# The load of U issued from ScalarE's queue, in a fused graph-mixing kernel on eight cores

## The chip, the cores and the metric

One Trainium2 chip, all 8 cores, one graph of the batch on each core; the cores run the same program on their own data and exchange nothing. The metric is device time in microseconds of the slowest core.

## The reference, cut to what matters

For each of 8 graphs there are x (2048 nodes x 64 channels) and a dense float32 adjacency matrix adj (2048 x 2048). U (2048 x 16) is shared.

```python
h = jnp.maximum(_layernorm(x), 0.0)
Ws = 0.5 * (adj + jnp.swapaxes(adj, -1, -2))
A = jax.nn.sigmoid(U @ U.T)
K = Ws * A
deg = jnp.maximum(K.sum(-1), 1e-12); d = rsqrt(deg)
x = x + w_scale * (K * d[:, None] * d[None, :]) @ h
h = jnp.maximum(_layernorm(x), 0.0)
for l in range(3):
    y = einsum('ji,jd->id', adj, h @ W[l]) + b[l] + h
    h = relu(layernorm(y) * gamma[l] + beta[l])
x = x + h
```

(`_layernorm` has eps 1e-5 and no weights; the einsum contracts over the source node j.)

## The kernel before, in words

A core holds the graph in tiles of 128 nodes, 16 block rows of 128 x 2048. Two large tensors lie in on-chip memory: `adjacency` (Wt) and `k_upper` (Kt), the upper triangle of block tiles of K. For each block row the host lays out the part of adj to the right of the diagonal tile and, transposed, the part below it. SyncE loads both (`load_row`, L330 to L339): the raw upper part to `adjacency` (L337), the diagonal tile and the transposed lower part to `k_upper` (L339), row after row, each row in one or two pieces of columns. The sum, times the gate, is made in `k_upper`. The lower tiles of `adjacency` hold the gates meanwhile and then the turned tiles of K; from L354 on SyncE loads the raw lower blocks over them for the three layers, each behind a wait for TensorE.

SyncE's queue is the only one that carries loads. Its order is written out by hand: U into `u_in` (L341), x into `x_residual` (L342), the 16 upper block rows (L343 to L345, 53 transfers with no wait in between), the constants (L346 to L352), the lower blocks (L354 to L366), and at the end the three stores of the result. `u_in` is a piece of the `adjacency` tensor that is not needed for adjacency until later.

Before the first product there is a start-up chain. VectorE clears some small tiles (L873 to L877; `eps_made`, the semaphore behind L874, releases ScalarE), waits for U (`u_loaded`) and splits it into three bfloat16 parts (L883, L887), lays them side by side (L890 to L894) together with ScalarE (`left_copies`, L576 to L579), and TensorE turns the result (`turn_factor`, L496 to L501) so that one bfloat16 matmul per unit (L387) gives U U^T with the precision of float32. ScalarE begins with a wait for `eps_made` (L586) and a small Sigmoid at L587, ahead of which its table is loaded. VectorE then works through a string of letters, `VECTOR_ORDER`, that begins "xRyaRwammaamm": x sums x over channels (L903, waits for `x_in`), R copies a half of the turned U out (L898), y centres x (L907), a adds the raw upper part of a unit to the transposed one (L683, waits for that piece's transfers), w adds the turned diagonal tile (L688), m multiplies with the gate (L699). TensorE and ScalarE have strings of their own (`TENSOR_ORDER`, `SCALAR_ORDER`). In TensorE's, w is the transpose of a row's diagonal tile (`turn_diagonal`, L390 to L396, the instruction is at L395); it waits for the first piece of that block row. In ScalarE's, L is `left_copies`, U copies the left turned factor, q squares x, s is the Sigmoid of a unit (L533), e moves a turned tile, d scales a node's features (L570).

After the upper rows comes TensorE's contraction (L423, L426), the residual and layer norm, and the three layers (L466), which are TensorE work almost alone.

The two engines' code at the place of the change:

```python
            sp.dma_start(u_in, U.rearrange("p (t r) -> p t r", t=T)).then_inc(u_loaded, 16)
            sp.dma_start(xr[:, :], x).then_inc(x_in, 16)
...
            act.wait_ge(eps_made, 1)
            nc.scalar.activation(root_set, eps[:, 0:1], ACT.Sigmoid)
            for kind, i in in_order(SCALAR_ORDER):
```

Of the kernel before, what the change touches and what calls it, by code (L numbers as in the profile page):

```python
# [27 lines left out]
def lower_pieces(N):  # L28

    T = N // P  # L30
    return [(m, p * N // 2, min((m + 1) * P, (p + 1) * N // 2)) for p in range(2) for m in range(p * T // 2, T)]


def beside_diagonal(m, lo):

    return max(lo, (m + 1) * P)


def adjacency_mixer(nc, x, upper, lower, U, w_scale, W, bias, gamma, beta, out):
# [5 lines left out]
    T = U.shape[1] // U_RANK  # L45
# [37 lines left out]
    def row_at(m):  # L83
        return (T * m - m * (m - 1) // 2) * P
# [11 lines left out]
    for m in range(0, T, 2):  # L96
        TURN_NEEDS.append((UNITS.index((m, (m + 1) // TC)), [(m + 1, m, 1)]))
        for c in range((m + 1) // TC, NC):
            to = range(max(m + 2, TC * c), TC * (c + 1))
            for n in to[::2]:  # L100
                TURN_NEEDS.append((UNITS.index((m + 1, c)), [(n, m, 2), (n + 1, m, 2)]))
    TURNS = [turn for _, turn in sorted(TURN_NEEDS, key=lambda turn: (turn[0], turn[1][0][0]))]


    OVER_SCRATCH = min(f for f, turn in enumerate(TURNS) for to, first, k in turn if to >= T - 4 and first + k > TC)

    def turns_needed(n):
        return 1 + max((f for f, turn in enumerate(TURNS) if n in [to for to, _, _ in turn]), default=-1)
# [32 lines left out]
    with ctx:  # L141
# [3 lines left out]
        def sem(name):  # L145
            return ctx.enter_context(nc.semaphore(name))
# [37 lines left out]
        def early(row, w, last=0):  # L184

            end = row * P - last
            return Wt[:, row, end - w:end]

        UW = T * R
        u_in = early(T - 3, UW).rearrange("p (t r) -> p t r", t=T)  # L190
# [63 lines left out]
        def nodes_of(ap, n):  # L254

            p, k0, k1 = PARTS[n]
            return half(ap, p).rearrange("p (a k) -> p a k", a=2)[:, :, k0 * C:k1 * C]
# [5 lines left out]
        u_loaded = sem("u_loaded")  # L263
        x_in = sem("x_in")
        w_in = [[sem(f"row_in_{m}_{q}") for q in range(sum(row == m for row, _, _ in UPPER))] for m in range(T)]
        lower_in = [[sem(f"lower_in_{m}_{p}") for p in range(2)] for m in range(T)]
        const_in = sem("const_in")
# [55 lines left out]
        @block.sync  # L323
        def _(sp):
            def rows_of(src, at, w):
                return src[at:at + P * w].rearrange("(p w) -> p w", w=w)

            LOWER = lower_pieces(N)

            def load_row(m, q):  # L330

                i = [j for j, piece in enumerate(UPPER) if piece[0] == m][q]
                lo, hi = UPPER[i][1:]
                src = sum(P * (2 * b - beside_diagonal(row, a) - a) for row, a, b in UPPER[:i])
                beside = beside_diagonal(m, lo)
                if beside < hi:
                    sp.dma_start(Wt[:, m, beside:hi], rows_of(upper, src, hi - beside)).then_inc(w_in[m][q], 16)  # L337
                at = row_at(m) - m * P
                sp.dma_start(Kt[:, at + lo:at + hi], rows_of(upper, src + P * (hi - beside), hi - lo)).then_inc(w_in[m][q], 16)  # L339

            sp.dma_start(u_in, U.rearrange("p (t r) -> p t r", t=T)).then_inc(u_loaded, 16)  # L341
            sp.dma_start(xr[:, :], x).then_inc(x_in, 16)  # L342
            for m in range(T):  # L343
                for q in range(len(w_in[m])):
                    load_row(m, q)  # L345
            sp.wait_ge(wl_zeroed, 1)  # L346
            for q in range(2):
                sp.dma_start(wl[q * C:(q + 1) * C, :, q * C:(q + 1) * C],
                             W.rearrange("d (l e) -> d l e", l=L)).then_inc(const_in, 16)
            for rows_sb, src in ((bs, bias), (gs, gamma), (be, beta)):  # L350
                sp.dma_start(rows_sb[:, :, :], src.partition_broadcast(P)).then_inc(const_in, 16)
            sp.dma_start(ws[:, :], w_scale.partition_broadcast(P)).then_inc(const_in, 16)  # L352

            def load_lower(m, p):  # L354

                lo, hi = p * N // 2, min((m + 1) * P, (p + 1) * N // 2)
                if m < T - 1:
                    sp.wait_ge(contracted[p], m + 1)
                else:
                    sp.wait_ge(acc_done, p + 1)  # L360
                src = sum(P * (b - a) for _, a, b in LOWER[:LOWER.index((m, lo, hi))])
                sp.dma_start(Wt[:, m, lo:hi], rows_of(lower, src, hi - lo)).then_inc(lower_in[m][p], 16)

            for p in range(2):
                for m in range(p * HT, T):
                    load_lower(m, p)  # L366
            for r, n in enumerate(range(2 * L, len(PARTS))):
                sp.wait_ge(result, r + 1)
                sp.dma_start(nodes_of(out, n), nodes_of(xr, n)).then_inc(out_stored, 16)
            sp.wait_ge(out_stored, 16 * 3)  # L370
# [155 lines left out]
        def _(act):  # L526
# [56 lines left out]
                nc.scalar.activation(ul[:, q * N // 2:(q + 1) * N // 2], u_banks[0][q], ACT.Copy).then_inc(u_ready[0], 1)  # L583


            act.wait_ge(eps_made, 1)  # L586
            nc.scalar.activation(root_set, eps[:, 0:1], ACT.Sigmoid)  # L587
            for kind, i in in_order(SCALAR_ORDER):
# [423 lines left out]
```

## Time and profile before

| | us |
|---|---|
| median of 2 runs | 176.04 (175.42 and 176.66) |
| the profiled execution, its own time | 175.48 |
| its span, slowest core (0) | 173.5 |
| spans of the eight cores | 171.9 to 173.5 |
| TensorE busy | 155.0 (89% of the span) |
| VectorE busy | 105.8 (61%) |
| ScalarE busy | 66.9 (39%) |
| DMA | 27.47 MB, mean 158 GB/s over the span |

The span goes from the first to the last instruction of one core; the execution's own time is a little more. All rows below are of that one profiled execution. A row of a timeline gives the start, the busy time, the engine and line, what is written from what, and in square brackets the idle time ahead with what ended it. In a chain each piece is followed back to what released it. SPq stands for SyncE's DMA issues.

### The profile page before, as it was taken

What the parts mean: (1) busy time and instruction counts of PE and PEld (TensorE: products, weight loads), DVE (VectorE), ACT (ScalarE), POOL (GpSimd) and SP (SyncE); (2) the same over time, 40 slices, a digit from 0 to 9 for tenths busy, and PEclk for the clock granted to TensorE, in tenths of its full rate; (3) what the DMA queues carried; (4) which work ended last, traced back from release to release, by engine and by line L of the source; (5) the groups of instructions that cost most, each with busy time, mean ns of one, the idle gap of its engine ahead of it and who ended that gap; (6) DMA issues with size and microseconds to landing.
All of it is one profiled execution on the core that took longest, in us unless ns stands there. A gap on an engine that the chain in (4) does not pass through costs nothing.

```text
span 173.5 us, 3311 instructions; the slowest of 8 cores (171.9 to 173.5 us)
## 1 busy us (share of the span) xinstructions
PE 155.0 (89%) x912; PEld 72.0 (41%) x912; DVE 105.8 (61%) x367; ACT 66.9 (39%) x227; POOL 15.9 (9%) x25
## 2 busy tenths in 40 slices
PE   0477989999989999999999999999999999999940
PEld 0442634454544553443333433433343435357620
DVE  3699899889998977086520274482046268504754
ACT  3368889989948736612200121100002120012120
POOL 2000011111115425500000000000000000000000
PEclk9997599999999999999999999999999999999998
DMA  6799999999999939999992000000000000000021
GB/s 74 230 326 324 316 318 334 311 329 312 270 308 329 265 99 339 337 326 347 282 327 94 0 4 0 0 0 0 0 4 2 0 0 4 0 0 0 4 91 30
DMA packets 13073, 27.47 MB, mean 158 GB/s; under 512 B 1920, under 2 KB 6016, under 8 KB 13056
## 3 DMA queue, kind: packets, MB, share of 16 engines
q1 hardware_dynamic: 13056, 27.27, 50.5%
q8 instruction: 8, 0.13, 0.3%
q14 instruction: 9, 0.07, 0.1%
HBM read 26.74 MB, written 0.52 MB: 157 GB/s over the span
## 4 chain that ended last, share of the span: by engine, by line
PE 58%; SPq 25%; DMA 7%; DVE 3%; issue 3%; ACT 2%; DVEq 0%; ACTq 0%
PE acc L466 43%; SPq L339 14%; SPq L337 10%; DMA k_upper<-upper 7%; PE acc L423 5%; PE gates L466 4%; PE turned L448 3%; PE acc L426 1%; ACT adjacency L543 1%; DVE x_residual L754 1%; PE turned L406 1%; PE turned L445 1%; ACT product_out L551 1%; DVE k_upper L851 1%; PE gates L395 1%
## 5 line engine op out<-in xcount | busy, mean ns | idle before, releaser
L466 PE MATMUL acc<-adjacency,k_upper 128*64 128x512 f32 (+1 forms) x384 | 76.9, 557 | 0.4 <-DVE k_upper L772 0.4
L466 PEld LDWEIGHTS acc<-adjacency,k_upper 128*64 128x64 f32 x384 | 27.3, 137 | 45.6 <-issue 43.6
L699 DVE SCALAR_TENSOR_TENSOR k_upper<-k_upper,adjacency 128x512 f32<-128x512 f32 (+3 forms) x40 | 23.8, 609 | 1.9 <-DVE k_upper L683 1.1
L543 ACT ACTIVATE adjacency<-turned 128x256 f32<-128x256 f32 (+1 forms) x64 | 23.3, 386 | 3.1 <-PE turned L406 3.1
L426 PE MATMUL acc<-k_upper,degree_h 128*64 128x512 f32 (+3 forms) x80 | 22.9, 544 | 0.1
L793 DVE SCALAR_TENSOR_TENSOR k_upper<-turned,k_upper 128x64 f32<-128x64 f32 x32 | 4.9, 221 | 28.2 <-PE turned L448 28.2
L533 ACT ACTIVATE adjacency<-gates 128x512 f32<-128x512 f32 (+3 forms) x40 | 20.7, 545 | 3.1 <-PE gates L387 3.1
L683 DVE TENSOR_TENSOR k_upper<-k_upper,adjacency 128x512 f32<-128x512 f32 (+3 forms) x36 | 21.0, 599 | 0.6 <-DMA k_upper<-upper 0.5
L551 ACT ACTIVATE product_out<-acc 128x512 f32<-128x512 f32 (+1 forms) x8 | 4.5, 568 | 43.0 <-PE acc L466 42.6
L406 PE MATMUL turned<-ident,k_upper 128*128 128x128 f32 x120 | 19.1, 292 | 0.3 <-ACT adjacency L543 0.3
L423 PE MATMUL acc<-adjacency,degree_h 128*64 128x512 f32 (+3 forms) x72 | 18.9, 531 | 0.2 <-ACT degree_h L570 0.2
L387 PE MATMUL gates<-u_right,u_left 128*128 128x512 bf16 (+3 forms) x40 | 14.9, 397 | 2.4 <-ACT adjacency L533 2.3
L406 PEld LDWEIGHTS turned<-ident,k_upper 128*128 128x128 f32 x120 | 14.4, 149 | 5.7 <-issue 4.9
L651 POOL TENSOR_TENSOR node_scale<-degree_times_variance,minus_half 128x1 f32<-128x1 f32 x16 | 11.4, 714 | 54.7 <-DVE degree_times_variance L714 51.2
L543 ACT ACTIVATION_READ_ACCUMULATOR adjacency<-turned 128x1 f32 x64 | 14.3, 224 | 0.0
L556 ACT ACTIVATE gates<-k_upper 128x512 f32<-128x512 f32 (+1 forms) x6 | 3.4, 566 | 20.6 <-DVE k_upper L830 16.6
L423 PEld LDWEIGHTS acc<-adjacency,degree_h 128*64 128x64 f32 x72 | 5.7, 136 | 8.6 <-issue 8.1
L426 PEld LDWEIGHTS acc<-k_upper,degree_h 128*64 128x64 f32 x80 | 6.7, 135 | 4.9 <-issue 4.2
L387 PEld LDWEIGHTS gates<-u_right,u_left 128*128 128x128 bf16 x40 | 4.1, 104 | 10.7 <-issue 10.1
L500 PE MATMUL turned<-ident_bf,adjacency 128*128 128x128 bf16 x16 | 1.9, 308 | 6.8 <-DVE adjacency L892 6.8
L570 ACT ACTIVATE degree_h<-degree_h,node_scale 128x64 f32<-128x64 f32 x16 | 5.7, 353 | 5.3 <-POOL node_scale L651 5.3
L466 PE MATMUL gates<-adjacency,k_upper 128*64 128x256 f32 x64 | 7.2, 379 | 0.0
(79 smaller groups left out, 121.3 us busy)
## 6 DMA issues: line engine op xcount, KB each, us to landing
adjacency<-lower SPq DMA_DIRECT2D x10, 512.0 KB, 10.9
k_upper<-upper SPq DMA_DIRECT2D x9, 512.0 KB, 15.4
adjacency<-upper SPq DMA_DIRECT2D x8, 512.0 KB, 14.5
k_upper<-upper SPq DMA_DIRECT2D x7, 256.0 KB, 14.3
adjacency<-upper SPq DMA_DIRECT2D x5, 256.0 KB, 12.2
adjacency<-lower SPq DMA_DIRECT2D x2, 448.0 KB, 10.7
adjacency<-lower SPq DMA_DIRECT2D x2, 384.0 KB, 11.2
adjacency<-lower SPq DMA_DIRECT2D x2, 320.0 KB, 10.7
```

The costliest lines, as they stand in the source:

```text
L337: sp.dma_start(Wt[:, m, beside:hi], rows_of(upper, src, hi - beside)).then_inc(w_in[m][q], 16)
L339: sp.dma_start(Kt[:, at + lo:at + hi], rows_of(upper, src + P * (hi - beside), hi - lo)).then_inc(w_in[m][q], 16)
L387: nc.tensor.matmul(gates[:, u % GATES, 0:unit_cols(m, c)], ul[:, m * P:(m + 1) * P], ur[:, n0:n0 + unit_cols(m, c)], start=True, stop=True ...
L406: t = nc.tensor.transpose(turned[:, f % TURNED, at:at + P], Kt[:, tile_at(m, n):tile_at(m, n) + P], ident[:, :])
L423: m = nc.tensor.matmul(acc[o:o + C, p, 0:lower], lhs, Wt[:, s, c * CH:c * CH + lower], start=False, stop=(s == T - 1), skip_group_check=True)
L426: m = nc.tensor.matmul(acc[o:o + C, p, lower:CH], lhs, Kt[:, unit_at(s, c):unit_at(s, c) + CH - lower], start=(s == 0), stop=(s == T - 1), ...
L466: m = nc.tensor.matmul(acc_of(n)[a * C:(a + 1) * C, :], h[l][:, j * C:(j + 1) * C], Wt[:, j, c * CH + k0 * P:c * CH + k1 * P], start=(j == ...
L533: nc.scalar.activation(gate_place(m, c), by_tile(gates[:, u % GATES, 0:unit_cols(m, c)]), ACT.Sigmoid).then_inc(gated, 1)
L543: copy = nc.scalar.activation(Wt[:, n, first * P:(first + k) * P], turned[:, f % TURNED, at:at + k * P], ACT.Copy, accum_out=rows[:, n, NC ...
L651: nc.gpsimd.tensor_tensor(scale[:, n:n + 1], deg_var[:, n:n + 1], expo[:, 0:1], ALU.pow).then_inc(scale_made, 1)
L683: nc.vector.tensor_tensor(Kt[:, at:at + n], Kt[:, at:at + n], Wt[:, m, lo:lo + n], ALU.add).then_inc(summed, 1)
L699: nc.vector.scalar_tensor_tensor(out=mine, in0=mine, scalar=1.0, in1=gate_place(m, c), op0=ALU.mult, op1=ALU.mult, accum_out=rows[:, m, c: ...
```

## The change

One DMA issue moves from the head of SyncE's program to the head of ScalarE's, ahead of its wait for the epsilon column. The data, the destination and the semaphore stay. SyncE's first transfer is then x and its second the first piece of block row 0; U goes by ScalarE's own queue.

```diff
-            sp.dma_start(u_in, U.rearrange("p (t r) -> p t r", t=T)).then_inc(u_loaded, 16)
             sp.dma_start(xr[:, :], x).then_inc(x_in, 16)
             for m in range(T):
                 for q in range(len(w_in[m])):
...
 
+            act.dma_start(u_in, U.rearrange("p (t r) -> p t r", t=T)).then_inc(u_loaded, 16)
             act.wait_ge(eps_made, 1)
             nc.scalar.activation(root_set, eps[:, 0:1], ACT.Sigmoid)
             for kind, i in in_order(SCALAR_ORDER):
```

## Rows read from the trace of the kernel before

**Rows 1.** Spans and mean granted clock of four of the eight cores.

```profile
core 0: 173.5 us, clock 0.976
...
core 2: 171.9 us, clock 0.975
core 3: 173.1 us, clock 0.976
core 4: 173.3 us, clock 0.988
```

**Rows 2.** Chain that ended last, core 0, in order of time: start, us, what.

```profile
47.05 11.58 DMA k_upper<-upper
...
58.87 0.30 PE gates L395
```

**Rows 3.** The same chain on cores 2, 3 and 4 (two rows).

```profile
16.70 0.45 PE gates L395
...
17.92 0.45 PE gates L395
...
5.38 12.59 DMA k_upper<-upper
...
18.22 0.45 PE gates L395
```

**Rows 4.** Stretches of core 0: us, busy of PE, PEld, DVE, ACT, POOL; PEclk, DMA share, GB/s.

```profile
2.00:3.00 1.00, 0.00 (x0) 0.00 (x0) 0.20 (x1) 0.80 (x2) 0.12 (x1) 1.00 0.38 131
3.00:6.00 3.00, 0.00 (x0) 0.00 (x0) 1.94 (x6) 0.21 (x1) 0.00 (x0) 1.00 0.97 116
6.00:7.00 1.00, 0.22 (x3) 0.25 (x4) 0.83 (x4) 1.00 (x2) 0.00 (x0) 1.00 0.96 317
```

**Rows 5.** The same columns, core 2.

```profile
2.00:5.00 3.00, 0.00 (x0) 0.00 (x0) 1.26 (x5) 0.80 (x2) 0.12 (x1) 1.00 0.96 229
5.00:7.00 2.00, 0.14 (x2) 0.17 (x3) 1.79 (x7) 1.13 (x2) 0.00 (x0) 1.00 0.88 209
```

**Rows 6.** The same columns, core 4.

```profile
2.00:3.00 1.00, 0.00 (x0) 0.00 (x0) 0.21 (x1) 0.81 (x2) 0.13 (x1) 1.00 0.54 131
3.00:6.00 3.00, 0.00 (x0) 0.00 (x0) 1.98 (x6) 0.26 (x1) 0.00 (x0) 1.00 0.98 134
6.00:7.00 1.00, 0.28 (x4) 0.31 (x5) 0.78 (x4) 1.00 (x2) 0.00 (x0) 1.00 0.93 324
```

**Rows 7.** DMA issues, core 0: what, engine, count, KB each, us from issue to landing.

```profile
x_residual<-x SPq DMA_DIRECT2D x1, 512.0 KB, 6.5
...
adjacency<-U SPq DMA_DIRECT2D x1, 128.0 KB, 2.4
```

**Rows 8.** Timeline of core 0: start, us, engine, line, what [idle before <-releaser].

```profile
1.06 0.39 SPq L341 DMA_DIRECT2D adjacency<-U  x1
...
1.31 1.28 ACT L587 ACT_TABLE_LOAD   x1 [1.31 <-DVE ln_eps_col L874]
...
1.51 0.42 SPq L342 DMA_DIRECT2D x_residual<-x  x1
...
3.55 0.29 DVE L883 CAST adjacency<-adjacency 128x256 bf16<-128x256 f32 x1 [1.34 <-DMA adjacency<-U]
...
5.79 1.57 ACT L579 ACTIVATE adjacency<-adjacency 128x768 bf16<-128x768 bf16 x2 [2.98 <-DVE adjacency L883]
...
8.07 1.22 DVE L903 TENSOR_REDUCE x_mean<-x_residual 128x16 f32<-128x1024 f32 x1 [1.24 <-DMA x_residual<-x]
...
16.80 0.45 PE L395 MATMUL gates<-ident,k_upper 128*128 128x128 f32 x1 [0.40 <-DMA k_upper<-upper]
```

**Rows 9.** Timeline of core 4: its first instruction that reads U.

```profile
3.50 0.29 DVE L883 CAST adjacency<-adjacency 128x256 bf16<-128x256 f32 x1 [1.29 <-DMA adjacency<-U]
```

**Rows 10.** Waits of VectorE on core 4, 4 to 19 us: total, times, longest.

```profile
DVE k_upper L683 <- DMA k_upper<-upper: 1.9, 2, 1.1
DVE x_mean L903 <- DMA x_residual<-x: 0.6, 1, 0.6
```

## The prediction, made before the changed kernel was run

> **What bounds the kernel now.** I read the view of the cores first, then the chain that ended last on each core, then the start of the program by stretches, landings and timeline, then VectorE's waits. The measured time is that of the slowest core. The profiled execution took 175.48 us for a span of 173.5 us, so 1.98 us lie around the span; the median of the two runs shown is 176.04 us, 0.56 us above the profiled one. The cores span 171.9 to 173.5 us [rows 1], and each computes the same program on data of its own, so the question is what makes a core one of 173 and not one of 172.
>
> The chain answers that. On cores 2, 3 and 4 it goes back to one transfer: the first piece of block row 1 (448 KB into the upper triangle of K), which the transpose of that row's diagonal tile waits for. On core 4 the transfer is issued at 5.38 us and has landed 12.59 us later, and the transpose starts at 18.22 us [rows 3]. The same transpose starts at 16.70 us on core 2 and 17.92 us on core 3 [rows 3]. Take it from the spans [rows 1]: 171.9 - 16.70 = 155.2, 173.1 - 17.92 = 155.2, 173.3 - 18.22 = 155.1. So on these cores the work after row 1's landing takes 155.1 to 155.2 us whatever the moment, and the landing sets the end. On core 0, the slowest, the chain goes back to a later transfer of the same queue: a piece of an upper row issued at 47.05 us that lands 11.58 us later, ahead of a transpose at 58.87 us [rows 2]; 173.5 - 58.87 = 114.6 us follow. Either way the stream of U, x and upper rows on SyncE's queue is what the end depends on, by how early it gets going, and TensorE's own work from there on.
>
> The start of that stream is ragged. On core 0 the 16 DMA engines move 131 GB/s from 2 to 3 us at a busy share of 0.38, which is 131 KB, just the 128 KB of U, then 116 GB/s over 3 us and only from 6 us on 317 GB/s [rows 4]. Core 2 has 229 GB/s from 2 to 5 us and 209 from 5 to 7 [rows 5]. By 7 us core 2 has moved 3 x 229 + 2 x 209 = 1,105 KB and core 4 131 + 3 x 134 + 324 = 857 KB [rows 5, 6]. The difference of 248 KB at some 320 GB/s is 0.8 us, half of the 1.5 us by which row 1's transpose stands earlier on core 2.
>
> **The change part by part.** First, what SyncE loses: the issue of U, from 1.06 us to the next issue at 1.51 us, 0.45 us [rows 8]. Every later issue of SyncE may stand up to 0.45 us earlier. Its other side is zero: the bytes ahead of row 1 stay the same, U's among them, and where the DMA engines are already full a shift of the issues moves nothing (U's 131 KB are some 0.41 us at 320 GB/s, and these still run before row 1 is in). The engines are not full at the start: a share of 0.38 from 2 to 3 us [rows 4]. So part of the 0.45 us is real. I take 0.3 us, nearer to the full value, because the idle share of that microsecond is 0.62 and 0.62 x 0.45 = 0.28. On core 0 the last upper row moves by the same 0.3 us: no wait of SyncE's queue stands between.
>
> Here a page bears on the price. The Trainium skill, "DMA: Bandwidth & Descriptors", section "Issuing engines are not separate DMA queues", says that transfers issued on several engines run on the same 16 DMA engines, and that only the issuer's time is saved. By that rule the gain is at most SyncE's issue time, which is the term above; no row here shows two queues at once.
>
> Second, what ScalarE gains: one DMA issue ahead of its wait for the epsilon column. No issue of ScalarE is in the trace; the nearest row is SyncE's, 0.39 us [rows 8], and from below it is 0. ScalarE now starts its table load at 1.31 us [rows 8], so with the issue in front it starts at about 1.5 us and ends at 2.8, the small Sigmoid behind it at about 3.0. Its next instruction, the copies of U's first part, starts at 5.79 us, after 2.98 us of idle time [rows 8]. The issue is hidden there 2.7 us deep; uncovered it would cost 0.2 to 0.4 us. Nothing else is queued behind it: ScalarE waits for no space, as no other transfer is on its queue.
>
> Third, U's own landing. U is issued at the same moment as before, 1.06 us, but x now leaves SyncE at that moment too, where it used to be 0.45 us behind and behind U on the same queue. U lands in 2.4 us and x in 6.5 us [rows 7]. So U can land unchanged, at 3.5 us, or at the other end as late as x, 1.51 + 6.5 = 8.0 us on core 0, a delay d of 0 to 4.5 us. What waits for U is VectorE's splitting of it, from 3.55 us on core 0 and 3.50 on core 4 [rows 8, 9], some 3.3 us of work, behind which x's sum, the turned U and the first gates are queued. Before the delay reaches row 1 it has to use up VectorE's waits: 1.24 us for x on core 0 [rows 8], and on core 4 0.6 us for x and 1.9 us for rows 0 and 1 together, 2.5 us in all [rows 10]. ScalarE and TensorE follow VectorE there. For the forecast I take d near 1 us: U has a queue of its own, its 128 KB are a quarter of x's 512 KB, and with the engines shared evenly both get 128 KB through after 262 KB, one U later than now: at the poor rate after 3 us, 116 GB/s [rows 4], these 131 KB are 1.1 us. A d of 1 us lies inside 2.5 us on core 4 and inside 1.24 us on core 0, so its price is zero there.
>
> The sum: 173.5 - 0.3 = 173.2 us of span, 175.2 us with the 1.98 us around it, and against the median of the runs 176.04 - 0.3 = 175.7 us.
>
> **The rivals.** *U is late (slower than before).* What would do it: the DMA engines take U and x in turns by packets. x has 128 rows of 4 KB and U 128 of 1 KB, so packet for packet U is through only when all of x nearly is, after 655 KB. On core 4 131 + 402 = 533 KB are moved by 6 us and the rest at 324 GB/s takes 0.4 us [rows 4, 6]: U lands at 6.4 us, d = 2.9. On core 0 it is 6.6 us (131 + 348 + 317 per us), d = 3.0. On core 4 VectorE has 2.5 us of waits, so 0.4 us are left over, and as the far end d = 3.9 (x's landing, 7.4 us, is 0.6 us after VectorE is ready at 6.8) leaves 1.4 us. I take 0.6 us: 173.9 us of span on core 4. Core 0 starts row 1's transpose at 16.80 us [rows 8], so after it there are 173.5 - 16.80 - 155.1 = 1.6 us of slack, which take up all but 0.2 us of its 3.0 - 1.2 = 1.8 us. Against the median this is 176.04 + 0.6 = 176.6 us. It decides from d = 2.5 us. For it speaks the poor rate between 3 and 6 us; against it, that SyncE's first issues still need time to get going, so that U may be well into its transfer before x competes.
>
> The Trainium skill, the same page, section "Queues, rings and completion order", states that each DMA engine goes round-robin between the queues with work, a packet at a time. By that rule it would be this rival, as far as both rings hold packets at once; no row here has a second queue of loads.
>
> *The start of the stream becomes that of core 2 everywhere.* If the poor stretch from 3 to 6 us comes at a fixed time, then 0.45 us more of running ahead of it may bring the slow cores to core 2's 1,105 KB, worth 0.8 us, and at most the 1.5 us between the transposes. I take 1.0 us: 175.0 us against the median. Core 0's late transfer speaks against the full value.
>
> *Nothing moves.* The bytes are the same and the poor stretch absorbs the 0.45 us: 176.0 us.
>
> *It does not do what it says.* If ScalarE's issue came only after the table load, at 2.6 us, U would be 1.5 us later, still inside core 4's 2.5 us, but 0.3 us over core 0's 1.24 us, where the later slack of 1.6 us takes it: the end stays within 0.1 us of the forecast. I count it with the forecast.
>
> **How the numbers follow.** Forecast (0.3 us gained) 0.42; U late 0.25; nothing moves 0.20; start like core 2's 0.13. The forecast is 175.7 us. Low end: the full 1.0 us, with 0.3 us more towards the 1.5 us bound, 174.7; high end: U late with the far end of 1.4 us, 177.4 us. In between lie the runs shown, 175.42 to 176.66 us, whose scatter of 1.2 us exceeds the forecast's 0.3. Two per cent, about what a measurement of this kernel can tell from no change, are 3.5 us. No case reaches that: the largest gain is 1.5 us and the largest loss 2.0 (d = 4.5 on a core with 2.5 us of waits). For causes outside these cases I leave 0.02 on the fast and 0.03 on the slow side.
>
> **What would show it.** In the changed profile: SyncE's first issue is x at about 1.06 us and the upper rows 0.45 us earlier each; ScalarE's table load starts at 1.5 us; VectorE's first cast of U stands between 3.5 and 5 us; row 1's transpose 0.3 us earlier on the cores that wait for it, with 155.1 us after it as before. The forecast is wrong if U's cast comes after 6 us and VectorE no longer waits for x or for row 1's transfer (then U's chain is the bound), or if span less transpose is no longer 155 us.

## The result, and the profile after

The changed kernel takes 177.32 us (median of 11 runs, 176.99 to 178.12) against 175.69 us for the kernel before (median of 10, 175.1 to 176.66): a ratio of 1.0097, 95% interval 1.0072 to 1.0122. It is slower by 1.6 us. The forecast was 0.3 us faster; the time lies just inside the stated range of 174.7 to 177.4 us, on the other side of no change.

The view of the cores, after, answers to [rows 1]:

```profile
core 0: 172.3 us, clock 0.981
core 1: 175.2 us, clock 0.987
core 2: 171.9 us, clock 0.991
core 3: 175.6 us, clock 0.973
core 4: 173.0 us, clock 0.987
core 5: 174.7 us, clock 0.990
core 6: 175.9 us, clock 0.985
core 7: 173.6 us, clock 0.972
```

The cores were within 1.6 us of each other; now they are 4.0 us apart, and core 2 is as fast as before, at 171.9 us. The clock is much as before, 0.972 to 0.991. The timeline of core 6, now the slowest, answers to [rows 8]:

```profile
1.06 0.39 SPq L341 DMA_DIRECT2D x_residual<-x  x1
1.07 0.40 ACTq L585 DMA_DIRECT2D adjacency<-U  x1
...
1.56 1.28 ACT L587 ACT_TABLE_LOAD   x1 [1.56 <-DVE ln_eps_col L874]
...
2.85 0.20 ACT L587 ACTIVATE root<-ln_eps_col 128x1 f32<-128x1 f32 x1
...
8.80 0.29 DVE L883 CAST adjacency<-adjacency 128x256 bf16<-128x256 f32 x1 [6.60 <-DMA adjacency<-U]
...
11.04 1.58 ACT L578 ACTIVATE adjacency<-adjacency 128x768 bf16<-128x768 bf16 x2 [7.99 <-DVE adjacency L883]
...
20.17 0.30 PE L394 MATMUL gates<-ident,k_upper 128*128 128x128 f32 x1
```

SyncE's first issue is x and ScalarE's is U, a hundredth of a microsecond apart. ScalarE's issue of 0.40 us moves its table load from 1.31 to 1.56 us, and 7.99 us of idle time follow the little Sigmoid. VectorE sits for 6.60 us until U is there and casts at 8.80 us instead of 3.92 (core 6 before); the copies that follow the split, and at 20.17 us row 1's transpose, come later by the same chain. The transfer of row 1 that the transpose waited for before has been there since 18.0 us. The landings after (core 6, then core 2) answer to [rows 7]:

```profile
x_residual<-x SPq DMA_DIRECT2D x1, 512.0 KB, 7.5
...
adjacency<-U ACTq DMA_DIRECT2D x1, 128.0 KB, 7.6
...
x_residual<-x SPq DMA_DIRECT2D x1, 512.0 KB, 4.0
...
adjacency<-U ACTq DMA_DIRECT2D x1, 128.0 KB, 4.1
```

U, which took 2.0 to 2.8 us on the eight cores before, now lands 0.1 to 0.2 us after x, four times its size, on both cores. The chain that ended last begins with it, on core 6 and on core 2, where before it went back to an upper row of SyncE's queue (core 2 in [rows 3]):

```profile
1.07 7.64 DMA adjacency<-U
...
1.07 4.13 DMA adjacency<-U
```

That is so on all eight cores. The stretches of core 6 (columns as in [rows 4]) and the list of queues, after:

```profile
2.00:3.00 1.00, 0.00 (x0) 0.00 (x0) 0.20 (x1) 0.99 (x2) 0.13 (x1) 1.00 0.46 74
3.00:7.00 4.00, 0.00 (x0) 0.00 (x0) 0.00 (x0) 0.05 (x1) 0.00 (x0) 1.00 0.99 208
7.00:9.00 2.00, 0.00 (x0) 0.00 (x0) 0.20 (x1) 0.00 (x0) 0.00 (x0) 1.00 0.99 290
```

```profile
q1 hardware_dynamic: 12912, 27.14, 51.0%
q10 hardware_dynamic: 144, 0.13, 0.5%
```

The new queue q10 is U's: 128 packets of data and 16 more, 0.13 MB. By U's landing at 8.7 us this core has moved about 1,380 KB, ten times U.

Per core, from the two traces (us from the core's first instruction): the start of VectorE's first cast of U, the start of row 1's transpose, and the span.

| core | cast before | cast after | transpose before | after | span before | after | span less cast, after |
|---|---|---|---|---|---|---|---|
| 0 | 3.55 | 5.61 | 16.80 | 16.81 | 173.5 | 172.3 | 166.7 |
| 1 | 3.47 | 8.12 | 17.02 | 19.64 | 173.0 | 175.2 | 167.1 |
| 2 | 3.63 | 5.29 | 16.70 | 16.49 | 171.9 | 171.9 | 166.6 |
| 3 | 3.96 | 8.54 | 17.92 | 20.00 | 173.1 | 175.6 | 167.1 |
| 4 | 3.50 | 6.08 | 18.22 | 17.61 | 173.3 | 173.0 | 166.9 |
| 5 | 3.16 | 8.12 | 17.12 | 19.32 | 172.2 | 174.7 | 166.6 |
| 6 | 3.92 | 8.80 | 16.29 | 20.17 | 172.0 | 175.9 | 167.1 |
| 7 | 4.00 | 6.54 | 17.60 | 18.00 | 172.7 | 173.6 | 167.1 |

The last column is the one to look at: with the change, span less cast is 166.6 to 167.1 us on every core, while before it ran from 168.1 to some 170 us. U has taken the place of row 1's transfer as what sets the end. From cast to row 1's transpose are 11.2 to 11.5 us, and 155.4 to 155.7 us follow. Before, 155.1 or 155.2 us followed on five of the six cores whose chain goes back to row 1's landing (2, 3, 4, 5 and 7), and 155.7 us on the sixth, core 6.

### The profile page after: what moved, and what is told of

It is laid out like the page before. It is cut to its first block, busy times and chain, and to the rows that moved or that the text cites. A ratio compares the mean times of both kernels' runs of the same rounds, so it can differ in the third digit from the quotient of the medians.

```text
span 175.9 us, 3311 instructions; the slowest of 8 cores (171.9 to 175.9 us)
## 1 busy us (share of the span) xinstructions
PE 152.8 (87%) x912; PEld 71.6 (41%) x912; DVE 105.2 (60%) x367; ACT 66.9 (38%) x227; POOL 16.1 (9%) x25
## 4 chain that ended last, share of the span: by engine, by line
PE 77%; ACT 7%; DVE 6%; DMA 4%; issue 4%; DVEq 0%; POOL 0%; ACTq 0%; POOLq 0%
PE acc L465 42%; PE turned L405 8%; PE acc L425 7%; PE acc L422 6%; DMA adjacency<-U 4%; PE gates L465 4%; PE gates L386 4%; PE turned L447 3%; ACT adjacency L532 2%; ACT adjacency L542 2%; PE turned L499 1%; PE gates L394 1%; DVE x_residual L754 1%; PE turned L444 1%; ACT u_left L582 1%
## 5 line engine op out<-in xcount | busy, mean ns | idle before, releaser
L405 PE MATMUL turned<-ident,k_upper 128*128 128x128 f32 x120 | 18.6, 287 | 1.5 <-DVE k_upper L699 1.1
L386 PE MATMUL gates<-u_right,u_left 128*128 128x512 bf16 (+3 forms) x40 | 14.2, 376 | 2.0 <-ACT adjacency L532 1.8
```

Of the source, the lines that this page charges most:

```text
L386: nc.tensor.matmul(gates[:, u % GATES, 0:unit_cols(m, c)], ul[:, m * P:(m + 1) * P], ur[:, n0:n0 + unit_cols(m, c)], start=True, stop=True ...
L405: t = nc.tensor.transpose(turned[:, f % TURNED, at:at + P], Kt[:, tile_at(m, n):tile_at(m, n) + P], ident[:, :])
```

## The experiments

Theory T: two transfers that start together on two queues share the 16 DMA engines in turns, U, first in line before, lands with its big neighbour, and the lateness of its chain is the whole price. The rivals name the queue, the traffic or x itself. Every ratio is to the kernel before on the same chip; that kernel's own median was 174.66 us beside the first four, 175.37 beside the next four, 174.97 beside the last two. The microseconds in the expectations were written against 175.69, so it is the ratios that can be compared.

**U alone at the head, still on ScalarE's queue (e1).**

```diff
+            sp.wait_ge(ident_made, 2)
             sp.dma_start(xr[:, :], x).then_inc(x_in, 16)
```

> U stays on ScalarE's queue, but SyncE waits for the identity (made by 1.76 us before), so x is issued at about 1.8 us, 0.75 us behind U. Theory T (the DMA engines take the two queues' packets in turns, so U lands with whatever it starts beside): U is alone at first and lands 2.1 to 3.2 us after its issue, and the time is back at the kernel before's, 175.3 to 176.2 us. Rival R1 (ScalarE's queue is slow in itself): U still takes 4 to 7.6 us, and the time stays at 177.0 to 177.6 us.

Landings and timeline of its core 5:

```profile
x_residual<-x SPq DMA_DIRECT2D x1, 512.0 KB, 6.0
...
adjacency<-U ACTq DMA_DIRECT2D x1, 128.0 KB, 2.0
...
1.07 0.38 ACTq L586 DMA_DIRECT2D adjacency<-U  x1
...
1.85 0.39 SPq L342 DMA_DIRECT2D x_residual<-x  x1
...
3.18 0.29 DVE L884 CAST adjacency<-adjacency 128x256 bf16<-128x256 f32 x1 [0.98 <-DMA adjacency<-U]
```

x is issued at 1.85 us, and U lands in 1.9 to 2.3 us on all cores, a little sooner than T said. Ratio 1.0002 (0.998 to 1.0025). ScalarE's queue carries U as quickly as SyncE's did; R1 falls. It also shows that x issued 0.34 us later than in the kernel before costs nothing that can be measured.

**x in smaller packets (e2).**

```diff
-            sp.dma_start(xr[:, :], x).then_inc(x_in, 16)
+            for k in range(0, T * C, T * C // 4):
+                sp.dma_start(xr[:, k:k + T * C // 4], x[:, k:k + T * C // 4]).then_inc(x_in, 16)
...
-                dve.wait_ge(x_in, 16)
+                dve.wait_ge(x_in, 16 * 4)
```

> U on ScalarE's queue at once, x on SyncE's as four transfers of 256 columns, so that x's packets are 1 KB as U's are. Theory T: packet for packet U is through after 256 KB and not after 640, landing 3.0 to 4.5 us after its issue, and the time is 175.3 to 176.5 us. Rival R1 (slow queue) and rival R2 (the queues share by bytes, or U's completion waits for all that is ahead): U lands as late as in the changed kernel, 4.1 to 7.6 us, and the time stays at 177.0 to 177.6 us.

Core 1's landings:

```profile
x_residual<-x SPq DMA_DIRECT2D x4, 128.0 KB, 3.5
adjacency<-U ACTq DMA_DIRECT2D x1, 128.0 KB, 3.6
```

U lands in 2.8 to 3.6 us, its issue unchanged beside x's, and the ratio is 1.003 (1.0005 to 1.0055). About two thirds of the loss are gone with the same bytes on the same two queues. The four issues also take 1.4 us more of SyncE, and x's first transfer is smaller as well as its packets. The next run asks whether it was only that; the one with U in 4 KB packets, further down, leaves x as it is.

**x in packets of 2 KB (e8).**

> As e2_x_in_1kb, with x in two transfers of 512 columns, packets of 2 KB. Theory T: U is through after 384 KB, between e2 (2.8 to 3.6 us from its issue) and the changed kernel (4.1 to 7.6 us): 3.2 to 5.2 us, ratio 1.002 to 1.007. Rival R2 (what helped in e2 was only that x's first transfer was smaller or its issues later): U lands as in e2, after 2.8 to 3.6 us, ratio at most 1.003.

```diff
-            sp.dma_start(xr[:, :], x).then_inc(x_in, 16)
+            for k in range(0, T * C, T * C // 2):
+                sp.dma_start(xr[:, k:k + T * C // 2], x[:, k:k + T * C // 2]).then_inc(x_in, 16)
...
-                dve.wait_ge(x_in, 16)
+                dve.wait_ge(x_in, 16 * 2)
```

Core 0's landings, the first half of x with U, and then the second half, issued at 1.5 us:

```profile
x_residual<-x SPq DMA_DIRECT2D x1, 256.0 KB, 4.4
adjacency<-U ACTq DMA_DIRECT2D x1, 128.0 KB, 6.1
...
x_residual<-x SPq DMA_DIRECT2D x1, 256.0 KB, 6.1
```

U lands after 4.0 to 6.7 us, on four cores later than the 5.2 us that one packet for one gave; on core 0 1.7 us behind the first half of x and 0.45 us ahead of the second. Ratio 1.0046 (1.0029 to 1.0063), inside T's. R2, which had U land as in e2, falls by the landings. These go by size in order: 2.8 to 3.6 us, 4.0 to 6.7 and, with x's 4 KB, 4.1 to 7.6 (the last two overlap for the most part); so do the ratios, 1.003, 1.0046 and 1.0097, of which the first two are not apart by their intervals. Turns of one packet against one are refuted as well. And the size of x's first transfer doubled along with its packets from e2 to e8, so these two runs do not say which of the two counts.

**The other way round (e3).**

```diff
-            sp.dma_start(xr[:, :], x).then_inc(x_in, 16)
+            sp.dma_start(u_in, U.rearrange("p (t r) -> p t r", t=T)).then_inc(u_loaded, 16)
...
-            act.dma_start(u_in, U.rearrange("p (t r) -> p t r", t=T)).then_inc(u_loaded, 16)
+            act.dma_start(xr[:, :], x).then_inc(x_in, 16)
```

> U first on SyncE's queue, x issued by ScalarE in the same moment. Theory T: it is the same meeting of the two, U lands with x after 4 to 7.6 us, time 176.9 to 177.8 us. Rival R1: now x is on the slow queue and U is not; U lands 2.0 to 2.8 us after its issue, time near 175.7 us.

Core 0's landings:

```profile
x_residual<-x ACTq DMA_DIRECT2D x1, 512.0 KB, 7.6
adjacency<-U SPq DMA_DIRECT2D x1, 128.0 KB, 7.8
```

U is back on SyncE's queue, at its head, and lands 0.1 to 0.2 us after x all the same, in 4.3 to 7.8 us. Ratio 1.0100 (1.0056 to 1.0144). It is the meeting of the two, not the queue that U is on.

**Something else beside it (e4).**

```diff
+            load_row(0, 0)
             sp.dma_start(xr[:, :], x).then_inc(x_in, 16)
             for m in range(T):
-                for q in range(len(w_in[m])):
+                for q in range(0 if m else 1, len(w_in[m])):
```

> U on ScalarE's queue at once, SyncE begins with block row 0's first piece (packets of 3.5 and 4 KB) and x comes third. Theory T: U is late behind row 0's first transfer of 448 KB as it was behind x, landing 3.8 to 7.3 us after its issue, time 176.8 to 178 us (x late as well). Rival R3 (it is x, its source or its address, that holds U up): U lands 2.0 to 3.0 us after its issue and the time is at most 176.2 us.

U takes 3.6 to 6.9 us, and the ratio is 1.0119 (1.0081 to 1.0156). R3 falls: x is nothing special, block row 0 holds U up as well. x is later too (6.8 to 9.0 us from its issue); whether that adds to the loss can't be told, as the two intervals overlap.

**Lateness alone (e5).**

```diff
             dve.wait_ge(u_loaded, 16)
+            dve.wait_ge(x_in, 16)
```

(in the kernel before)

> The kernel before with one wait more: VectorE's first cast of U waits for x as well, so it starts with x's landing, at 6 to 8.1 us, while all loads stay on SyncE's queue in the old order. Theory T says that the lateness of U's chain is the whole price of the change: on every core span less the start of the cast comes to 166.6 to 167.3 us once the cast is later than 5.5 us, and the ratio to the kernel before is 1.004 to 1.012. Rival R4 (the price is in the two queues' traffic, not in U's lateness): ratio 0.999 to 1.002, and span less cast stays at 168 us or more.

Two rows of the timeline of its core 3:

```profile
7.83 0.29 DVE L884 CAST adjacency<-adjacency 128x256 bf16<-128x256 f32 x1 [5.63 <-DMA x_residual<-x]
...
19.36 0.30 PE L395 MATMUL gates<-ident,k_upper 128*128 128x128 f32 x1
```

All loads are as before, U lands in 2.2 to 3.3 us and is left lying until x is there; the casts start at 6.33 to 7.83 us. Span less cast is 166.6 to 167.1 us on all cores, the changed kernel's figure to the tenth, and from 7.83 to 19.36 us are the 11.5 us to row 1's transpose. Ratio 1.0067 (1.0049 to 1.0085). R4 falls: a price of the second queue's traffic itself does not show. The ratio is below the changed kernel's as the latest cast is, 7.83 against 8.80 us.

**The gain side alone (e6).**

```diff
-            act.dma_start(u_in, U.rearrange("p (t r) -> p t r", t=T)).then_inc(u_loaded, 16)
...
+            nc.vector.memset(u_in, 0.1).then_inc(u_loaded, 16)
             dve.wait_ge(u_loaded, 16)
```

> Leaves out the load of U: VectorE fills its place with 0.1, so the gates are constants. SyncE begins with x as in the changed kernel, and U neither competes nor is late. This is the gain side of the change alone, and 128 KB fewer. The forecast's first term (0.3 us, 0 to 0.45) with the missing bytes' 0.4 us: ratio 0.995 to 0.999 and row 1's first transfer 0.3 to 0.9 us earlier. Rival R5 (the queue's start gives nothing back): ratio 0.9995 to 1.002.

Row 1's first transfer lands at 15.6 to 16.2 us, where it was 16.1 to 18.0, which is 0.7 us earlier at the median of the cores (16.2 against 16.8). The ratio is 0.9983 (0.9965 to 1.0002): 0.3 us, with an interval from 0.6 us to nothing, so that R5 is not excluded. Where the rest went, the chain of core 1 shows, the slowest of this kernel:

```profile
28.71 16.37 DMA k_upper<-upper
```

It goes back to an upper row issued at 28.71 us, as core 0's went back to a late one before [rows 2]. An earlier row 1 gives way to the bound of the later rows. Even with U for nothing there are some 0.3 us to have, and by the interval no more than 0.6.

**How much lead U needs (e7).**

```diff
+            sp.wait_ge(eps_made, 1)
             sp.dma_start(xr[:, :], x).then_inc(x_in, 16)
```

> As e1_x_waits, but SyncE waits only for the epsilon column (made at 1.23 us), so x is issued some 0.25 to 0.3 us behind U instead of 0.8. Theory T with a lead that counts from the first packets: U lands 2.1 to 3.5 us after its issue, ratio 0.998 to 1.003. Rival R6 (U needs the whole 0.45 us lead of before or more, else it is as late as x): U lands after 4 us or more on several cores, ratio 1.005 to 1.012.

Core 0's landings, the slowest U of the eight:

```profile
x_residual<-x SPq DMA_DIRECT2D x1, 512.0 KB, 6.3
adjacency<-U ACTq DMA_DIRECT2D x1, 128.0 KB, 3.1
```

x is issued at 1.32 us, 0.26 us behind U, and U lands in 2.1 to 3.1 us. Ratio 0.9988 (0.9968 to 1.0009). A quarter of a microsecond undoes the loss; R6 falls.

**The same bytes of U in fewer packets (e9).**

```diff
-            act.dma_start(u_in, U.rearrange("p (t r) -> p t r", t=T)).then_inc(u_loaded, 16)
+            act.dma_start(Wt[0:P // 4, T - 5, 0:4 * UW], U.rearrange("(a b) c -> a (b c)", b=4)).then_inc(u_loaded, 16)
...
-            dve.wait_ge(u_loaded, 16)
+            nc.vector.memset(u_in, 0.1).then_inc(u_loaded, 1)
+            dve.wait_ge(u_loaded, 17)
```

> The changed kernel with U read as 32 packets of 4 KB in place of 128 of 1 KB, to a place that nothing reads; U's own place is filled with 0.1 by VectorE, so the gates are constants, and the cast still waits for the transfer's semaphore. The bytes are the same, the packets a quarter. Theory T (the queues take turns by packets, some one to three of SyncE's for one of U's): U needs a quarter of the turns and lands 2.0 to 3.4 us after its issue; ratio 0.997 to 1.003. Rival R2 (turns by bytes, or whole transfers in turn): U lands after 4.1 us or more, as in the changed kernel; ratio 1.005 to 1.012.

Core 3's landings:

```profile
x_residual<-x SPq DMA_DIRECT2D x1, 512.0 KB, 5.4
adjacency<-U ACTq DMA_DIRECT2D x1, 128.0 KB, 4.9
```

The ratio is T's, 1.0005 (0.9982 to 1.0027), and the landing is neither's: 3.7 to 4.9 us, later than T's 3.4 and mostly at the early end of R2's. U is now 0.2 to 1.6 us ahead of x instead of 0.1 to 0.2 behind, and some 685 to 905 KB have been moved when it lands, against 933 to 1,376 KB in the changed kernel, 789 to 1,117 KB in e8 and 355 to 568 KB in e2 (186 to 478 KB before). So it matters how U itself is cut up, with x the same one transfer, and whole transfers in strict turn are out, but no simple count of turns gives these figures. U's 32 rows also go to 32 partitions instead of 128 and to another place, and no run parts that from the number of packets. That U's packets and x's decide how long U takes is therefore likely and not shown; that U's lateness comes from starting beside a large transfer, and is the price, does not hang on it.

**x behind row 1 (e10).** Row 1's landing bound most cores before, so the next run, again an edit of the kernel before, gets x's bytes out of its way.

```diff
+            for q in range(len(w_in[0])):
+                load_row(0, q)
+            load_row(1, 0)
             sp.dma_start(xr[:, :], x).then_inc(x_in, 16)
-            for m in range(T):
-                for q in range(len(w_in[m])):
+            for m in range(1, T):
+                for q in range(0 if m > 1 else 1, len(w_in[m])):
...
-    VECTOR_ORDER = ("xRyaRwammaammawsmamvbaammsawammbamamwsaambmamawmsbamamaamwsbmaammsbawmaaammwsbmaammaswba"
+    VECTOR_ORDER = ("RaRwammaammawsmxaymvbaammsawammbamamwsaambmamawmsbamamaamwsbmaammsbawmaaammwsbmaammaswba"
...
-    SCALAR_ORDER = ("LLUqssssesssssssUssessdesessesesdsseseedsesseedsesseesdesseedssesesdeseeedeseedeedsedsee"
+    SCALAR_ORDER = ("LLUssssesssssqssUssessdesessesesdsseseedsesseedsesseesdesseedssesesdeseeedeseedeedsedsee"
```

> The kernel before with x loaded behind block row 1's first piece, and VectorE's sum and centring of x and ScalarE's squares moved to where x has landed. U leads alone on SyncE's queue. If the landing of row 1's first transfer (1.6 us of x's bytes ahead of it) sets the end, as span less transpose = 155.1 us says, ratio 0.991 to 0.997. If the later transfers (core 0's chain at 58.9 us) or the work between take over, ratio 0.998 to 1.004.

Both expectations miss: the ratio is 1.0105 (1.0071 to 1.0139). Its core 0, a wait of TensorE up to 60 us and row 1's transpose:

```profile
PE gates L390 <- ACT adjacency L536: 5.6, 7, 3.9
...
15.10 0.45 PE L398 MATMUL gates<-ident,k_upper 128*128 128x128 f32 x1
```

The transpose does come 1.7 us earlier (15.10 against 16.80 us), but 159.0 us follow instead of 156.7. VectorE centres x only from 18.5 to 19.7 us, ScalarE's squares stand in its fixed order and wait 3.6 us for that, and the gates queued behind them keep TensorE waiting for up to 3.9 us. The order written here wastes what the landing gave; whether a better one would keep it was not tried.

## Why the prediction was wrong

The mechanism that won stands in it as the first rival, at a chance of 0.25 and a price of 0.6 us. That the time is inside the stated range is luck. The range was built on a median of 176.04 us from two runs, and ten runs of the kernel before have 175.69; the loss itself, 1.6 us, is more than the 1.4 us that the range allowed for.

*What bounds the kernel.* Right: row 1's landing and the later upper rows did set the end before, with 155.1 us behind the one. E6 moves the first and runs into the second.

*SyncE's 0.45 us.* The term is small, as forecast, but its size is not confirmed. E6 gives 0.3 us (from 0.6 faster to nothing) with U's bytes gone too, and these alone were put at 0.4 us. In the changed kernel row 1's transfer lands 1.1 and 0.8 us earlier than before on cores 0 and 2 (15.5 and 15.6 us), but 2.0 us later on core 6, and 0.1 us earlier at the median of the cores. One step of the term has a gap. It carried the 0.3 us through to the last upper rows, as no wait of SyncE's queue stands between. In the kernel before, two pieces of the chain of core 0 are

```profile
3.39 0.79 SPq L339
...
11.74 3.96 SPq L339
```

An issue that took 0.39 us at the head takes 0.79 us and then up to 3.96 us, with no wait in the code. So from 3.4 us on something holds SyncE's issues back, most likely the transfers ahead of them, and a start 0.45 us earlier need not reach the later rows.

*ScalarE's issue.* Right: 0.40 us, hidden by idle time on all cores.

*U's landing: the step that failed.* The text took a delay of near 1 us, from an even share of bytes (both get 128 KB through after 262 KB), and so put its price at nothing. The delay was 1.7 to 5.0 us. Some 933 to 1,376 KB had been moved when U landed, so the other queue got far more than half of the engines while both had work. The rows ahead of the prediction could not give the share, but they had no ground for the even one either; the bounds written there, 0 to 4.5 us, were what the rows gave, and the sizes of the packets, the only thing at hand that could pick a value between them, spoke for the upper end, not for the one chosen.

*The rival's price.* It counted one packet for one, 655 KB, a d of 2.9 to 3.0 us, and took 0.6 us. Two terms were short. The delay went up to 5.0 us, past 4.5. And the slack was taken from core 4, 2.5 us, while the time is that of the slowest of eight: with 11.2 to 11.5 us from cast to transpose, core 4 really had 3.2 to 3.5 us of slack (18.22 - 3.50 - 11.2 to 11.5) but core 6 only 0.9 to 1.2 us (16.29 - 3.92 - 11.2 to 11.5), and core 6 got U last of all, 4.9 us later than before. Its span rose by 3.9 us, those 4.9 us less 1.0. These are two single executions, and the one after is above its kernel's median, 177.83 against 177.32 us.

*Turns by packets.* The Trainium skill, "DMA: Bandwidth & Descriptors", section "Queues, rings and completion order", says that each DMA engine goes round the queues with work a packet at a time, a packet being a bundle of typically 9 to 17 descriptors. The runs agree in direction: U is late beside a large transfer on another queue, and e2 and e9 bring it in earlier. The rival took each row of 1 or 4 KB as one packet, as the profile counts them, and came to 655 KB; the runs show some 933 KB at the least, and the measurement decides. What a turn is worth stays open here. The same page's section "Issuing engines are not separate DMA queues" says that a second issuing engine only saves issue time. The gain agrees with it, 0.3 us in e6 and at most 0.6; the loss comes beside it.

*What would show it.* The sign named ahead of the run was the right one: cast after 6 us and VectorE waiting neither for x nor for row 1 means that U's chain is the bound. Six of the eight cores cast after 6 us. The other two cast at 5.3 and 5.6 us, and there too the chain begins with U, and span less cast is 166.6 and 166.7 us.

## What to carry to other kernels

One queue is also a priority: a small transfer that a long chain waits for goes first on it and alone, and moving it beside a large one takes that away even though its issue comes no later. If it has to go on another queue, let the large transfer start a little later; 0.26 us were enough here. And price a delay on the core with the least slack, not on the one that is slowest today.

## What the hardware showed that was not expected

The cores split in pairs. In the changed kernel's trace one core each of 0 and 1, 2 and 3, 4 and 5, 6 and 7 gets U after 4.1 to 5.4 us and its neighbour after 7.0 to 7.6 us; the spans follow, 172.3 and 175.2, 171.9 and 175.6, 173.0 and 174.7, 175.9 and 173.6 us. In other runs of it the spans of a pair change places (pair 4 and 5: 176.0 and 173.3 us in one). So one core of a pair has its first loads 2.1 to 3.3 us ahead of the other, and in e3 and e8, where U is late as well, 1.5 to 2.9 us. What decides which is first was not tried. Before the change a difference was there too in x's landing on three of the pairs (6.5 and 5.4 us on cores 0 and 1, 4.5 and 6.0 us on 2 and 3, 4.6 and 6.2 us on 6 and 7), but U, alone at the head, took 2.0 to 2.8 us on all cores.
